# The shared expert's down weights are prepared during the early attention steps instead of at its end

**Profiler page.** One profiled execution on the slowest core, in us unless ns is written; L12 is line 12 of the kernel. 1 busy time (PEld: TensorE's weight loads), 2 busy tenths in 40 slices (PEclk: granted clock), 3 DMA queues, 4 the chain that ended last, 5 costly groups with the idle time before them and its releaser, 6 DMA issues.

```text
span 417.6 us, 11545 instructions
## 1 busy us (share of the span) xinstructions
PE 391.2 (94%) x4071; PEld 288.5 (69%) x4096; DVE 295.8 (71%) x601; ACT 273.0 (65%) x541; POOL 192.9 (46%) x192
## 2 busy tenths in 40 slices
PE   7989998999889867999999999999999999999993
PEld 4655466788668767999965666666666666666892
DVE  6996478898698763789778677767767775555542
ACT  4688667566666437475657778778687856656640
POOL 1000006577767964113445555565665565564240
PEclk9999999999999989899999999999999999999998
DMA  7850020001930069962322243344334333433224
GB/s 268 314 85 17 0 103 2 2 27 23 357 142 28 17 241 312 291 203 31 77 64 66 39 64 65 53 60 68 53 54 64 59 58 53 70 60 44 34 27 113
DMA packets 26253, 38.70 MB, mean 93 GB/s; under 512 B 4996, under 2 KB 20340, under 8 KB 26072
## 3 DMA queue, kind: packets, MB, share of 16 engines
q1 hardware_dynamic: 16120, 25.53, 19.3%
q0 software_dynamic: 7488, 10.27, 15.8%
q10 hardware_dynamic: 2592, 2.18, 1.6%
HBM read 27.60 MB, written 10.36 MB: 91 GB/s over the span
## 4 chain that ended last, share of the span: by engine, by line
PE 63%; DVE 17%; issue 7%; ACT 6%; DMA 4%; ACTq 1%; DVEq 1%; SPq 0%; POOLq 0%
PE ps L1508 23%; PE ps L1546 14%; PE ps L1516 8%; PE ps L1336 5%; PE ps L1525 4%; DVE wx L946 4%; PE ps L1479 3%; DMA wx<-in_wexp 2%; DVE xres L1009 2%; DVE tmp L1023 1%; DVE st L1012 1%; PE ps L1322 1%; DMA tmp<-in_decay_tables 1%; DVE rs L1041 1%; DVE st L862 1%
## 5 line engine op out<-in xcount | busy, mean ns | idle before, releaser
L1508 PE MATMUL ps<-wx,tmp 128*128 (+1 forms) x448 | 103.0, 379 | 1.1
L540 POOL DMA_INDIRECT out<-tmp,dk x39 | 66.2, 1699 | 70.7 <-DMA out<-tmp,dk 57.5
L1546 PE MATMUL ps<-wx,tmp 128*128 (+1 forms) x660 | 80.9, 273 | 0.2 <-DVE tmp L1193 0.2
L774 ACT ACTIVATE tmp<-tmp 128x512 bf16<-128x512 f32 x55 | 34.6, 629 | 63.3 <-DVE tmp L1184 37.3
L1508 PEld LDWEIGHTS ps<-wx,tmp 128*128 128x128 bf16 x468 | 44.2, 98 | 46.0
L1546 PEld LDWEIGHTS ps<-wx,tmp 128*128 128x128 bf16 x660 | 63.8, 98 | 16.0 <-DVE tmp L1193 0.5
L533 POOL DMA_INDIRECT tmp<-h2rows,src_i x39 | 41.4, 1061 | 20.9 <-issue 9.8
L1516 PE MATMUL ps<-tmp,wx 128*128 128x128 bf16 x768 | 48.9, 225 | 1.5 <-ACT tmp L765 1.5
L1199 DVE SCALAR_TENSOR_TENSOR woutg<-modr,w_hl,woutg 128x256 f32<-128x256 f32 x39 | 18.9, 485 | 42.7 <-ACT woutg L783 42.7
L1516 PEld LDWEIGHTS ps<-tmp,wx 128*128 128x128 bf16 x768 | 46.6, 101 | 1.8 <-issue 1.7
L1193 DVE TENSOR_TENSOR tmp<-tmp 128x512 bf16<-128x512 f32 x55 | 38.7, 704 | 6.8 <-ACT tmp L774 6.6
(11 more groups left out here) (195 smaller groups left out, 704.6 us busy)
## 6 DMA issues: line engine op xcount, KB each, us to landing
wx<-in_wexp SPq DMA_DIRECT2D x27, 512.0 KB, 5.5
xres<-in_x SPq DMA_DIRECT2D x4, 512.0 KB, 8.2
h2rows<-h2s ACTq DMA_DIRECT2D x16, 128.0 KB, 3.6
out<-h2s SPq DMA_DIRECT2D x12, 128.0 KB
h2s<-in_wmod SPq DMA_DIRECT2D x1, 1024.0 KB, 9.3
wx<-decay_rows SPq DMA_DIRECT2D x16, 64.0 KB
modr<-mod_rows SPq DMA_DIRECT2D x1, 1024.0 KB, 4.7
wx<-in_wqkvu SPq DMA_DIRECT2D x1, 768.0 KB, 8.4
```

The source lines that it names most:

```text
L540: e.indirect_dma_start(t["out"], bass.IndirectOffsetOnAxis(ap=dst_i[:, j:j + 1], axis=0), yb[(NA + j) % 2], None, compute_op=ALU.add).then ...
L774: e.activation(hs[p][:, 0:FF], hf[p], ACT.Copy).then_inc(s["inner_high"], 1)
L1508: ins = e.matmul(ps[:, bank, :], xT[p][:, (2 * a + k) * P:(2 * a + k + 1) * P], wx[:, bass.ds(at_ + weights(part, w) + k * FF, FF)], start ...
L1546: ins = e.matmul(half(DOWN_BANKS[p], 0, D), inner[:, (KF * a + k) * P:(KF * a + k + 1) * P], wx[:, bass.ds(off, D)] if routed(f) else wx[: ...
```

**Timings so far.**

- median of 3 runs: 421.03 us (420.88 to 421.03)
- the profiled execution: 419.39 us, its span 417.6 us
- busy share: TensorE, VectorE, ScalarE, GpSimd: 94%, 71%, 65%, 46%
- TensorE idle ahead of the first shared expert tile, at 152.08 us: 2.75 us, ended by a ScalarE copy (line 732)
- VectorE's line 1041 (one value per partition) in the step at 133.6 us, with no scaling on GpSimd: 0.16 us
- GpSimd's idle stretches in steps 2 to 4, ahead of 71.47 and of 77.40 us: 2.06 and 3.77 us
- one scaling of half the down weights on GpSimd (line 523, four of them): 1.28 us

**Reference program.**

```python
x = x + ga * attention(layernorm(x) * (1 + ca) + sa)
h = layernorm(x) * (1 + cb) + sb
shared_out = (silu(h @ sh_gate.T) * (h @ sh_up.T)) @ sh_down.T
for e in range(8):                        # top 2 of 8 experts per row
    out = out + ((silu(h @ ex_gate[e].T) * (h @ ex_up[e].T)) @ ex_down[e].T) * comb[:, e:e + 1]
x = x + gb * (out + shared_out)           # gb: one row of 256 factors per batch
```

**Change tried.** The down weights are loaded right after the modulation rows, into a buffer that is free until late in the attention. GpSimd scales them in steps 0 to 3 in place of steps 14 to 17, two halves for each batch. The pieces are split in another order: down for batch 0 in step 2, down for batch 1 in step 9, gate in step 11, up in step 13. Gate and up are still loaded in the middle of the attention, in two transfers in place of three. TensorE waits for all four low parts before its first shared tile; ScalarE waits for the split of each down piece before it writes the rows that lie in its buffer.

```diff
...
 NV = 2 * (D + DH)
 HALF = 2 * (3 * KD * GN) + 2 * GT * NV
 RING = (5, 4, 7, 6)
+PARTS_AT, SCALED_AT = (2, 9, 11, 13), (0, 1, 2, 3)
 COPIES = NH + 7
 PASSES = ((0, 0), (0, 1), (1, 0))
...
             at_ = HOMES[x] + 2 * q * PIECE
             return wx[:, at_:at_ + 2 * PIECE].bitcast(f32)
-        early_stage = att[:, 0:NPIECE * PIECE]
+        early_stage = att[:, 0:2 * PIECE]
+        raw_down, first_down = ([early_rows[:, (c + NC * b) * D:(c + 2 + NC * b) * D] for b in range(2)] for c in (NC - 2, NC - 4))
         rt = w_parts[:]
         rused = [0]
...
                  "out_product rms_root rms_inverse x1_made ln2_stats ln2_moments ln2_root ln2_inverse "
                  "ln2_shift ln2_rows h2_scaled h2_made h2_high h2_low h2_turned h2_taken logit_product "
                  "logits_taken counts_loaded expert_high expert_low "
-                 "shared_loaded shared_high shared_low routing routing_exp ranks rows_found "
+                 "shared_loaded down_loaded shared_high shared_low routing routing_exp ranks rows_found "
                  "low_marked tile_marked marks_weighted rows_turned rows_taken shared_rows_taken gate_product "
                  "up_product gate_silu inner_made inner_high inner_low inner_turned inner_taken "
                  "weight_made down_product shared_taken result_made gate_weighted gate_scaled x1_stored weights_stored rows_added "
...
-        def shared_part(stage, at_):
-            return early_stage[:, stage * PIECE:(stage + 1) * PIECE], wx[:, at_[0]:at_[0] + PIECE], wx[:, at_[1]:at_[1] + PIECE]
-        SHARED_PARTS = [shared_part(0, [SHARED_AT + weights(0, a) for a in range(2)]), shared_part(1, [SHARED_AT + weights(1, a) for a in range(2)]),
-                        shared_part(0, [SHARED_AT + weights(2, a) for a in range(2)]), shared_part(2, [SECOND_DOWN + a * PIECE for a in range(2)])]
-        SHARED_PARTS_AT = (9, 10, 16, 18)
+        def shared_part(whole_, at_):
+            return whole_, wx[:, at_[0]:at_[0] + PIECE], wx[:, at_[1]:at_[1] + PIECE]
+        def both_halves(c):
+            return early_rows.rearrange("p (b c d) -> p b c d", b=B, d=D)[:, :, c:c + 2].rearrange("p b c d -> p b (c d)")
+        SHARED_PARTS = [shared_part(both_halves(NC - 4), [SHARED_AT + weights(2, a) for a in range(2)]),
+                        shared_part(both_halves(NC - 2), [SECOND_DOWN + a * PIECE for a in range(2)]),
+                        shared_part(early_stage[:, 0:PIECE], [SHARED_AT + weights(0, a) for a in range(2)]),
+                        shared_part(early_stage[:, PIECE:2 * PIECE], [SHARED_AT + weights(1, a) for a in range(2)])]
+        SHARED_PARTS_AT = PARTS_AT
...
                         t["mod"].unsqueeze(0).to_broadcast([P, B, 4 * D])).then_inc(s["mod_rows"], 16)
+            e.wait_ge(s["mod_products"], 2)
+            for a in range(2):
+                e.dma_start(raw_down[a], t["wexp"][NSH, :, 2, a * PIECE // 2:(a + 1) * PIECE // 2]).then_inc(s["down_loaded"], 16)
             first = NT // 2
             e.wait_ge(s["k_turned"], first)
             e.wait_ge(s["kv_product"], first)
...
             e.wait_ge(s["scores"], first)
             e.wait_ge(s["values_added"], first)
             e.wait_ge(s["y_gated"], first)
-            for q in range(NPIECE):
+            for q in range(2):
                 e.dma_start(early_stage[:, q * PIECE:(q + 1) * PIECE], t["wexp"][NSH, :, q, :]).then_inc(s["shared_loaded"], 16)
             def load_expert(n, x):
...
             e.wait_ge(s["scores"], NT)
             for x in range(3, NE):
                 load_expert(x - 1, x)
-            e.wait_ge(s["shared_low"], NPIECE + 1)
+            e.wait_ge(s["shared_low"], len(SHARED_PARTS))
             load_expert(NE - 1, 0)
...
             def scale_down(b, part):
-                part = slice(part * PIECE // 2, (part + 1) * PIECE // 2)
-                down, other_ = early_stage[:, 2 * PIECE:3 * PIECE][:, part], early_stage[:, 0:PIECE][:, part]
-                if b == 0:
-                    e.wait_ge(s["shared_loaded"], 16 * NPIECE)
-                    e.wait_ge(s["shared_low"], 1)
+                if b == 1:
+                    e.wait_ge(s["shared_scaled"], part + 1)
+                elif part == 0:
+                    e.wait_ge(s["down_loaded"], 16 * 2)
                 else:
-                    e.wait_ge(s["shared_scaled"], 2)
-                e.tensor_tensor((other_, down)[b].rearrange("p (k n) -> p k n", n=D), down.rearrange("p (k n) -> p k n", n=D),
+                    e.wait_ge(s["woutg_made"], B)
+                e.tensor_tensor((first_down, raw_down)[b][part].rearrange("p (k n) -> p k n", n=D), raw_down[part].rearrange("p (k n) -> p k n", n=D),
                                 modr[:, b, 3:4, :].to_broadcast([P, KF // 2, D]), ALU.mult).then_inc(s[("shared_scaled", "second_scaled")[b]], 1)
             for n in range(N_IT):
                 step_attention(n)
-                if 14 <= n < 18:
-                    scale_down((n - 14) // 2, n % 2)
+                if n in SCALED_AT:
+                    scale_down(SCALED_AT.index(n) // 2, SCALED_AT.index(n) % 2)
             def gather(j):
                 wait(e, "weight_made", j - 1)
...
                     wait(e, "h2_made", h + 1)
                     if h == 0:
                         e.wait_ge(s["woutg_made"], B)
+                    if h == NT - 8:
+                        e.wait_ge(s["shared_low"], 1)
+                    if h == NT - 4:
+                        e.wait_ge(s["shared_low"], 2)
                     e.activation(h2s[:, tile_of(h)[0], 0:D], h2[:, h % 2], ACT.Copy).then_inc(s["h2_high"], 1)
                 if mine(v):
                     wait(e, "values_added", v + 1)
...
                                  scale=rs2[:, m % 2, 3:4], bias=rs2[:, m % 2, 4:5]).then_inc(s["ln2_rows"], 1)
                 if n in SHARED_PARTS_AT:
                     whole_, high, _ = SHARED_PARTS[SHARED_PARTS_AT.index(n)]
-                    e.wait_ge(s["shared_loaded"], 16 * NPIECE)
-                    if n == SHARED_PARTS_AT[2]:
+                    if n == SHARED_PARTS_AT[0]:
                         e.wait_ge(s["shared_scaled"], 2)
-                    if n == SHARED_PARTS_AT[3]:
+                    elif n == SHARED_PARTS_AT[1]:
                         e.wait_ge(s["second_scaled"], 2)
+                        e.wait_ge(s["values_added"], NT // 2)
+                        e.wait_ge(s["kv_product"], NT // 2)
+                    else:
+                        e.wait_ge(s["shared_loaded"], 16 * 2)
+                    if n < SHARED_PARTS_AT[2]:
+                        high, whole_ = (a_.rearrange("p (b n) -> p b n", b=B) if len(a_.shape) == 2 else a_ for a_ in (high, whole_))
                     e.activation(high, whole_, ACT.Copy).then_inc(s["shared_high"], 1)
                 if mine(l):
                     tile = tile_of(l)[0]
...
                     x = SHARED_PARTS_AT.index(n - 1)
                     whole_, high, low = SHARED_PARTS[x]
                     e.wait_ge(s["shared_high"], x + 1)
+                    if x < 2:
+                        low, high = (a_.rearrange("p (b n) -> p b n", b=B) for a_ in (low, high))
                     e.tensor_tensor(low, whole_, high, ALU.subtract).then_inc(s["shared_low"], 1)
             count = [0]
...
                         e.wait_ge(s["expert_low"], NPIECE)
                 else:
                     wait(e, "inner_low", f + 1)
-                    if f < B:
-                        e.wait_ge(s["shared_low"], NPIECE + f)
                 down_free(e, f)
                 for n in range(3 * KF):
                     k, (a, w) = n // 3, PASSES[n % 3]
...
                 if n == NT:
                     values(n - 1)
                     e.wait_ge(s["weighted"], NT)
-                    e.wait_ge(s["shared_low"], 2)
+                    e.wait_ge(s["shared_low"], len(SHARED_PARTS))
                     e.wait_ge(s["state_made"], NSTATE)
                     turn_rows(0)
                     turn_h2(n - 4)
```

**Effect.** Faster: a run takes 1.6% less time than it did.

The kernel after takes 414.38 us (median; 413.23 to 415.34), the kernel before beside it 420.95 us: a ratio of 0.9843, with a 95% interval of 0.9814 to 0.9872, or 6.6 us faster. The profiled execution took 414.96 us. Single executions of either kernel differ by up to 2.6 us; measured again beside the experiments, the kernel before had medians of 419.9 and 420.94 us.

A forecast was written before the change was run, and what follows sets the result against it. Waits through VectorE and ScalarE were taken to bound the attention, TensorE the kernel from about 152 us. 4.1 us removed less 1.8 us added gave 2.3 us gained: 418.6 us, range 416.6 to 420.7.

The forecast's parts named there:

- Late work off the chain: Ahead of TensorE's first shared tile: VectorE's slowed line 1041 and ScalarE's two down splits go, 1.1 + 0.95 + 1.04 + 1.04 = 4.1 us.
- The clock: At TensorE's first shared tile: a little more gained if its idle stretch and the lower clock after it shrink; no size.
- The added early work: Inside the attention: two more splits, a lone one 1.4 to 1.6 us, four 6 us against 4.2 now, 1.8 us back.
- the loads would be there in time: Step 9: the 1.59 us wait for shared weights goes, because the split needing the late load moves to step 11.
- GpSimd had room: Steps 0 to 3: GpSimd's idle time takes the four scalings of 1.28 us with little loss.

**Why the prediction was wrong.**

It had the direction right, and gave 418.6 us with a floor of 416.6 where the kernel takes 414.4. The main cause of the measured gain is that the late preparation left the chain of waits ahead of the shared expert and in its first tiles: this gave 4.1 us, as predicted. With it TensorE's idle stretch ahead of the first shared tile shrank from 2.75 to 0.62 us, and TensorE, which had then run at its lower clock, stayed at full clock: 3.0 us more, which the prediction left almost uncounted. The early work, priced at 1.8 us, cost 1.0.

**Late work off the chain: right, with its size.** The prediction gave 4.1 us for the late scalings that slowed a small VectorE operation (1.1 and 0.95 us) and for two copies of 1.04 us on ScalarE. In a pair of traces, one of each kernel, both with an early fall of the clock, these stretches became shorter by 1.32 + 1.88 + 0.94 = 4.1 us. The VectorE operation (128 rows of one value) took 1.25 us while GpSimd's scaling ran (both ended at 144.8 us, the scaling having started first) and takes 0.16 us now. The Trainium skill says of the pair of SBUF ports that these two engines share that it is "an exclusive lock, not a bandwidth split", and that a VectorE operation with two SBUF inputs needs it against a GpSimd operation that reads SBUF (SBUF — State Buffer, section "SBUF: two separate sides"); the trace agrees, 1.25 us against 0.16.

**The clock: the step that failed.** The prediction added "a little more" if the idle stretch and the lower clock behind it shrink, with no number. The granted clock was 0.54 to 0.61 at 152 to 156 us, behind 2.75 us in which TensorE did nothing, and 0.50 to 0.69 at 166 to 170 us, behind two more waits. Equal groups of 24 matmuls took 2.0 to 2.8 us there and take 1.50 us in the kernel after. With the operations between them that is 1.63 + 1.41 = 3.0 us, more than the whole predicted gain of 2.3, and it could have been read from the trace before: the 24 matmuls of the first tile took 2.77 us and those of the next group 1.50. When copies on ScalarE made the idle stretch of the new kernel 1.56 us, the clock stayed at 1.00; with one copy of 1.05 us more the stretch was 2.50 us, both falls came back, and the first shared down matmul came 3.99 us later, counted from the last attention step. The time rose from 415.8 to 419.5 us, or by 2.4 us (0.7 to 4.0) when each is compared with its own run of the old kernel. The Trainium skill says that "the default state is throttled, and activity releases the throttle" (TensorE: Matmul & The Clock Gate, section "What's actually happening"); the rows agree, 0.54 behind the idle stretch and 1.00 without it.

**The clock alone brought little to the end.** With only TensorE's idle time filled by matmuls whose result nothing reads in the old kernel, the clock stayed at full speed, but the first shared down matmul came 2.2 us sooner and not 3.0, because ScalarE waited 1.92 us for VectorE where it had waited 0.99. Another 0.9 us was lost by 199 us, where TensorE had waited 0.72 us for VectorE's routing. The time was 0.9984 of the old kernel's, with an interval from 0.9962 to 1.0006, so by time this run does not show a gain. I put both losses down to the late work that VectorE and GpSimd still had in this kernel; no run took away that alone, so this is not shown. With the late scalings and splits cut to 16 columns in the old kernel, and nothing moved to the early steps, both gains came through: 414.07 us beside 420.94, 5.0 to 8.6 us by the interval. So 4.1 and 3.0 us are the two parts when the late work goes first; they are not two gains that each stand alone.

**The added early work: priced too dear.** The prediction charged 1.8 us for two more splits inside the attention, from 1.4 to 1.6 us for each of four. The two in the middle of the attention cost that (two steps of 6.24 and 5.85 us each time, where plain ones take 5.29: 1.5 us); those at its two ends cost 1.0 and 1.1. The early scalings and the split in step 2 cost 1.0 us up to the eighth step; the other three splits, set against the old two with their wait of 1.59 us for the weights, cost nothing more in sum (1.12 us less from step 8 to 13, 1.12 us more from 13 to 15). So 0.8 us of the miss is here. That the loads would be there in time and that GpSimd had room was right: the first scaling and the split in step 2 (67.09 and 72.10 us in a second trace of the new kernel) have no wait for a load ahead of them.

Sum by the traces: 4.1 + 3.0 - 1.0 = 6.1 us, against 6.6 us measured. The rest is within what single executions differ by (up to 2.6 us).

**What to carry to other kernels.**

Before pricing an idle stretch of TensorE, look at how long the same matmuls take behind it and further on: where they differ, the stretch costs its own length and the slow work after it, and a shorter one may give back both. What is short enough these runs do not settle: behind 0.52 to 1.56 us ahead of the first shared tile the clock stayed up in all five traces that had it, behind 2.50 and 2.75 us it fell in all three, and behind 1.91 us elsewhere it did both. Work with no input from the stage ahead of it, such as scaling weights, belongs where the engines wait for one another anyway, and not ahead of the hand-over to the stage that fills TensorE. When one wait is taken away alone, see which engine ends the next one; here VectorE's routing was close behind.

**What the runs showed that was not expected.**

Idle stretches of TensorE ahead of the first shared tile that were not far apart in length differed sharply in what followed: 1.56 us left the granted clock at 1.00 (one trace), 2.50 and 2.75 us were followed by 0.50 to 0.72 (three traces). The second fall, at 166 to 170 us, came only in the traces that had the first: with two late copies on ScalarE put back into the new kernel the waits at 161 and 163 us were as long (0.64 and 1.53 us) as in the old kernel, and the clock there stayed at 1.00. A fall at about 66 to 74 us, in the first steps of the attention, comes in some executions only, and it shows that the length of an idle stretch does not decide alone. All eight traces have the same idle stretch of 1.90 or 1.91 us there, in which TensorE waits for VectorE. Behind it the granted clock fell to 0.50 in six of them and stayed at 1.00 in two. The old kernel, unchanged, did both; in its first trace 32 equal matmuls behind the stretch took 1.08 us:

```profile
67.22 0.40 PE L1371 MATMUL ps<-identb,wx 128*128 128x128 bf16 x4 [1.90 <-DVE wx L1030]
...
68.31 1.08 PE L1409 MATMUL ps<-wx 128*32 128x128 f32 x32
```

and in its second trace 1.86 us:

```profile
67.78 0.40 PE L1371 MATMUL ps<-identb,wx 128*128 128x128 bf16 x4 [1.91 <-DVE wx L1030]
...
68.88 1.86 PE L1409 MATMUL ps<-wx 128*32 128x128 f32 x32
```

From its first to its eighth operation of line 1023, one for each step, the old kernel took 35.71 us without the fall and 37.06 us with it. All four traces of the new kernel and of its variants have the fall, and two of the four of the old one; whether the early work makes it more frequent stays open.
